# The order of the expert tiles on TensorE in a fused embedding, attention and mixture-of-experts layer

## The chip, the cores and the metric

One core of a Trainium2 chip runs the whole kernel. The metric is the device time of one execution in microseconds (us). Engines are named as in the profile: PE (TensorE matmul), PEld (its weight loads), DVE (VectorE), ACT (ScalarE), POOL (GpSimd), SP (SyncE, which only issues transfers here).

## The reference

The input is 16 batches of 256 token numbers. Three parts follow each other:

```python
h = tok(x, conv_w)                        # sum of three gathered rows: the token before, this one, the next
h = h + attn(layernorm(h), W_qk, W_v, b_v)
h = h + ffn(layernorm(h), Wr, br, Wgate, bgate, W1, W3, W2)
# ffn, for each of 16 experts e, over all 4096 tokens xf; tw is zero but for the chosen experts
out = out + tw[:, e:e+1] * ((silu(xf @ W1[e]) * (xf @ W3[e])) @ W2[e])
```

The model width is 128, the hidden width 512. A token has at most four experts with a weight that is not zero (two groups, two experts in each).

## The kernel before

**Chunks.** The 4096 tokens are cut into 8 chunks of 512. The front part of a chunk is: gather of the embedding rows (POOL), `embed`, layer norm, attention (two batches, `b` = 0 and 1), routing, and `send`, in which POOL scatters every token's normalised row up to four times, one region of DRAM for each expert. 16 `send` transfers belong to a chunk.

**Tiles.** The expert part works on tiles of 128 sent rows of one expert, 143 in all, in stages of 16 tiles; the last stage has 47. SP loads a tile (`load_rows`), with RING = 4 places. Then, for a tile t: `transpose_xs` (PE), `copy_xsT` (ACT) and `low_of_xs` (DVE), which split the transposed rows into a high and a low part in float32r; `gate` and `up`, three products each over 512 columns (high by high, high by low, low by high); `silu` (ACT, L566) into `hid`; `hidden` (DVE, L876 and L879), which multiplies `hid` by the weight and by `up_bank`; `transpose_hid` (PE, L1126), four transposes; their copies into `hidT` (ACT, L571 and L575); `down` (PE, L1136), four float32 products that the profile counts as eight; `copy_y` (ACT, L587); and `add` (POOL, L434), which adds the rows to `sums` in DRAM by an indirect transfer.

**Order.** Every engine has its own program, written out in full: for k in FIRST to LAST (-3 to 6), for s in 0 to 15, a `tile_begin`, then the front work of that step, then a `tile_end`. Step s of stage k works around tile t = 16(k-1) + s - 8; front work of chunks k+3 (embedding, scores), k+2 (attention, `route`) and k+1 (choosing the experts, `count_places`, `send`) hangs on fixed values of s. The step indices from t = 88 to 142 have no front work; they are called the tail here. On PE a step t is `gate(t+1)`, `transpose_hid(t)`, `find_weights(t+2)`, `transpose_xs(t+2)`, `up(t+1)`, the front work, `down(t)`. On DVE it is `hidden(t+1)`, `low_of_xs(t+2)`, front work. On ACT it is the low copy of `hidT` for t, `silu(t+1)`, the high copy, `copy_xsT(t+2)`, front work, `copy_y(t)`. POOL runs `add(t-1)`, then two sends in steps 0 to 3 or one in steps 8 to 15, and in steps 12 and 15 the gathers of chunk k+4 (for k up to 3).

**What holds a stage back.** The first `load_rows` of a stage waits for all sends of its chunk, and SP issues it with its step t = 16(k-1) - 4, which is s = 4. In stage k = 6 SP also stores 16 tiles of padding, four in each of steps 9 to 12, behind `regions_ready`; the last eight sends of chunk 7 come after step 15 without an `add` between them.

**Buffers.** `hidden(t)` waits until `add(t-4)` has landed, since it writes the ring place `add_to[t % 4]`. `low_bank` and `high_bank` take the first and second half of the transposed `hid`. `xT` and `qT` are one tile each for the attention part. The last two of eight pieces of the expert weights are loaded into space that two early chunks use for gathered rows (`taps_at`), so SP waits for their last reader at k = -1, s = 12.

## Time and profile before

| | |
|---|---|
| median of 3 runs | 728.11 us (725.92 to 728.58) |
| profiled execution | 727.81 us, of which 726.1 us are the span from first to last instruction |
| PE busy | 571.5 us (79%) |
| DVE, ACT, POOL busy | 333.8, 339.4, 388.6 us |
| mean granted TensorE clock | 0.915 |
| first `gate` | 143.49 us into the span |
| tail | from 508.47 us; last `add` issued at 702.43 us |

Busy times overlap, so they don't add up to the span. An engine that is idle costs nothing unless the chain of waits passes through it. PE's ends are modelled, so starts are safer than ends.

### The profile page before, as it was taken

To read this page: it belongs to the slowest core of one execution; us is meant where nothing else is said; L and a number is where in the kernel's file an instruction comes from. 1 tells how busy PE (TensorE), PEld (TensorE's weight loads), DVE (VectorE), ACT (ScalarE), POOL (GpSimd) and SP (SyncE) were. 2 spreads that over 40 slices of the span, in tenths; PEclk is the share of its full clock that TensorE was granted. 3 is DMA by queue.
4 is the path that set the end of the run, shared out by engine and by line. 5 is a ranking of instruction groups with operands and counts; after the bars stand their busy time and mean duration, and the time that the engine had idled before them with its cause. 6 is when DMAs were issued, how large, how long until landed. Compare 5 with 4: busy or idle time off the path is not lost.

```text
span 726.1 us, 14136 instructions
## 1 busy us (share of the span) xinstructions
PE 571.5 (79%) x3373; PEld 478.7 (66%) x3373; DVE 333.8 (46%) x1242; ACT 339.4 (47%) x961; POOL 388.6 (54%) x328
## 2 busy tenths in 40 slices
PE   3753646499789888988898998897799999999960
PEld 2542434378668776877686777776577777777740
DVE  2278566445365537445644644542433223323313
ACT  2465534254565546554656554544344444444430
POOL 7200746447656764776466567666744444444440
PEclk9677576689999999999999999999999999999995
DMA  6980621214333423333333333345333323233329
GB/s 201 405 257 14 223 75 59 80 39 83 69 59 56 93 53 59 78 74 57 59 55 57 69 56 65 60 73 105 61 41 43 44 41 44 40 44 41 43 35 331
DMA packets 65259, 62.45 MB, mean 86 GB/s; under 512 B 9120, under 2 KB 54432, under 8 KB 65184
## 3 DMA queue, kind: packets, MB, share of 16 engines
q0 software_dynamic: 26736, 25.19, 21.4%
q1 hardware_dynamic: 37296, 34.27, 15.8%
q10 hardware_dynamic: 1152, 2.10, 0.8%
q8 instruction: 35, 0.57, 0.4%
q14 instruction: 40, 0.33, 0.2%
HBM read 33.92 MB, written 27.60 MB: 85 GB/s over the span
## 4 chain that ended last, share of the span: by engine, by line
PE 39%; DVE 19%; issue 13%; POOL 11%; DMA 6%; ACT 5%; SPq 4%; DVEq 3%; POOLq 0%; ACTq 0%
PE bank L1104 9%; DVE hid L879 7%; PE bank L1106 7%; PE bank L1105 6%; PE bank L1126 6%; POOL sent L420 6%; POOL sums L434 3%; PE bank L1136 3%; DVE xsT L868 3%; POOL taps L411 2%; DVEq L872 2%; DMA taps<-embedding,ids_sb 2%; PE bank L1100 2%; DMA sums<-y,add_to 1%; ACT L566 1%
## 5 line engine op out<-in xcount | busy, mean ns | idle before, releaser
L434 POOL DMA_INDIRECT sums<-y,add_to x143 | 224.7, 1571 | 189.8 <-ACT y L587 102.5
L879 DVE SCALAR_TENSOR_TENSOR hid<-hid,xs,bank 128x512 f32<-128x512 f32 x143 | 106.9, 748 | 267.6 <-PE bank L1106 231.9
L420 POOL DMA_INDIRECT sent<-rows,send_to x128 | 126.4, 988 | 112.5 <-DVE send_to L818 74.4
L1104 PE MATMUL bank<-w_high,xsT 128*128 x286 | 141.5, 495 | 39.8 <-DVE xsT L868 39.0
L1136 PE MATMUL bank<-w_sb,hidT 128*128 x1144 | 164.4, 286 | 6.9 <-ACT hidT L575 6.5
L1136 PEld LDWEIGHTS bank<-w_sb,hidT 128*128 128x128 f32 x1144 | 154.8, 193 | 19.8 <-issue 8.9
L571 ACT COPY hidT<-bank 128x256 f32<-128x256 f32 x143 | 53.2, 372 | 154.5 <-PE bank L1126 150.9
L1106 PE MATMUL bank<-w_high,xsT 128*128 x286 | 115.2, 403 | 0.0
L1105 PE MATMUL bank<-w_low,xsT 128*128 x286 | 115.1, 403 | 0.0
L1104 PEld LDWEIGHTS bank<-w_high,xsT 128*128 128x128 f32 x286 | 55.3, 193 | 61.1 <-issue 61.0
L587 ACT COPY y<-bank 128x128 f32<-128x128 f32 x143 | 37.9, 265 | 113.9 <-PE bank L1136 113.9
L1126 PE MATMUL bank<-wide,hid 128*128 128x128 f32 x572 | 88.1, 277 | 0.0
L1126 PEld LDWEIGHTS bank<-wide,hid 128*128 128x128 f32 x572 | 73.3, 144 | 20.2 <-issue 1.2
L566 ACT ACTIVATE hid<-bank 128x512 f32<-128x512 f32 x143 | 85.5, 598 | 0.6 <-issue 0.2
L1106 PEld LDWEIGHTS bank<-w_high,xsT 128*128 128x128 f32 x286 | 55.2, 193 | 12.7
L1105 PEld LDWEIGHTS bank<-w_low,xsT 128*128 128x128 f32 x286 | 56.0, 196 | 0.2
L575 ACT COPY hidT<-bank 128x256 f32<-128x256 f32 x143 | 52.5, 367 | 0.0
L579 ACT CAST xsT<-bank 128x128 fp32r<-128x128 f32 x143 | 40.7, 285 | 6.9 <-PE bank L1100 6.9
L1100 PE MATMUL bank<-wide,xs 128*128 128x128 f32 x143 | 40.0, 280 | 4.9 <-DMA xs<-sent 4.9
L868 DVE TENSOR_TENSOR xsT<-bank,xsT 128x128 fp32r<-128x128 f32 x143 | 40.6, 284 | 0.2 <-ACT xsT L579 0.2
L411 POOL DMA_INDIRECT taps<-embedding,ids_sb x32 | 32.1, 1004 | 12.1 <-issue 8.8
L876 DVE CAST add_to<-xs 128x1 int32<-128x1 f32 x143 | 21.9, 153 | 33.5 <-issue 15.8
(166 smaller groups left out, 621.4 us busy)
## 6 DMA issues: line engine op xcount, KB each, us to landing
xs<-sent SPq DMA_DIRECT2D x143, 72.5 KB
w_raw<-w SPq DMA_DIRECT2D x16, 512.0 KB, 10.1
w_sb<-w SPq DMA_DIRECT2D x8, 512.0 KB, 12.1
w_raw<-sums SPq DMA_DIRECT2D x16, 256.0 KB, 5.7
sums<-y,add_to POOLq DMA_INDIRECT x143
sums<-y SPq DMA_DIRECT2D x1, 2048.0 KB, 18.6
sums<-h SPq DMA_DIRECT2D x8, 256.0 KB, 2.5
sent<-rows,send_to POOLq DMA_INDIRECT x128
```

What stands on the lines that cost most here:

```text
L420: nc.gpsimd.indirect_dma_start(out=sent[:, :], out_offset=bass.IndirectOffsetOnAxis(ap=send_to_of[:, c % 2, s, t:t + 1], axis=0), in_=rows ...
L434: nc.gpsimd.indirect_dma_start(out=sums[t % 2][:, :], out_offset=bass.IndirectOffsetOnAxis(ap=add_to[:, t % RING:t % RING + 1], axis=0), i ...
L566: nc.scalar.activation(hid[:, :], gate_bank[:, :], ACT.Silu).then_inc(gated_ready, 1)
L571: nc.scalar.copy(hidT[:, 0:HID // 2], low_bank[:, 0:HID // 2]).then_inc(hidT_low, 1)
L868: tt(xsT[:, t % 2, 1, :], xs_bank[:, 0:P], xsT[:, t % 2, 0, :].bitcast(F32), ALU.subtract).then_inc(xsT_low, 1)
L879: stt(hid[:, :], hid[:, :], xs[:, t % RING, bass.ds(column, 1)], up_bank[:, :], ALU.mult, ALU.mult).then_inc(hid_ready, 1)
L1100: nc.tensor.transpose(xs_bank[:, 0:P], xs[:, t % RING, 0:D], ident).then_inc(xs_transposed, 1)
L1104: mm(to[:, :], xsT[:, t % 2, 0, :], high, start=True, stop=False)
L1105: mm(to[:, :], xsT[:, t % 2, 0, :], low, start=False, stop=False)
L1106: return mm(to[:, :], xsT[:, t % 2, 1, :], high, start=False, stop=True)
L1126: last = nc.tensor.transpose(to[:, m * P:(m + 1) * P], hid[:, at:at + P], ident)
L1136: last = mm(y_bank[:, 0:D], hidT[:, m * P:(m + 1) * P], w2_sb[:, bass.ds(weights_at[t] + m * D, D)], start=(m == 0), stop=(m == HK - 1))
```

## The change

On PE a step t becomes `gate(t+2)`, `up(t+2)`, `find_weights(t+3)`, `transpose_xs(t+3)`, front work, `down(t)`, `transpose_hid(t+1)`. `hid` gets two places, by the parity of the tile. The two PSUM banks of the transposes become one (`hid_bank`), with one copy of 512 columns. DVE takes `low_of_xs(t+3)` before `hidden(t+2)`. The steps begin at t = -3. Apart from this `xT` and `qT` move into the part of the gathered rows that is no longer needed; their space must then live until the scores are done, so three waits move from `xn_transposed` to `scores_done`.

```diff
-        gate_bank, up_bank, low_bank, high_bank, xs_bank, y_bank, front0, front1 = bank
+        gate_bank, up_bank, hid_bank, xs_bank, y_bank, front0, front1 = bank
+        def xT_of(c, b):
+            return taps_at[c][:, 2 * b, D:TAPS * D]
+        def qT_of(c, b):
+            return taps_at[c][:, 2 * b + 1, D:TAPS * D]
-        hid = sb("hid", [P, HID])
+        hid = sb("hid", [P, 2, HID])
-            return t if -2 <= t < TILES else None
+            return t if -3 <= t < TILES else None
# SP, before weight pieces 6 and 7, and POOL in gather
-                        sp.wait_ge(xn_transposed, nth(RINGED - 1, BC - 1))
+                        sp.wait_ge(scores_done, nth(RINGED - 1, BC - 1))
-                    pool.wait_ge(xn_transposed, nth(0 if c == RINGED else c - 1, b))
+                    pool.wait_ge(scores_done, nth(0 if c == RINGED else c - 1, b))
# ACT
-                act.wait_ge(high_transposed, t)
-                nc.scalar.activation(hid[:, :], gate_bank[:, :], ACT.Silu).then_inc(gated_ready, 1)
+                if t >= 2:
+                    act.wait_ge(hid_transposed, t - 1)
+                nc.scalar.activation(hid[:, t % 2, :], gate_bank[:, :], ACT.Silu).then_inc(gated_ready, 1)
+            def copy_hidT(t):
+                act.wait_ge(hid_transposed, t + 1)
                 act.wait_ge(down_done, t)
+                nc.scalar.copy(hidT[:, :], hid_bank[:, :]).then_inc(hidT_ready, 1)
...
                 if t >= 0:
-                    copy_low(t)
-                if 0 <= t + 1 < TILES:
-                    silu(t + 1)
-                if t >= 0:
-                    copy_high(t)
-                if t + 2 < TILES:
-                    copy_xsT(t + 2)
+                    copy_hidT(t)
+                if 0 <= t + 2 < TILES:
+                    silu(t + 2)
+                if t + 3 < TILES:
+                    copy_xsT(t + 3)
# DVE
-                if 0 <= t + 1 < TILES:
-                    hidden(t + 1)
-                if t + 2 < TILES:
-                    low_of_xs(t + 2)
+                if t + 3 < TILES:
+                    low_of_xs(t + 3)
+                if 0 <= t + 2 < TILES:
+                    hidden(t + 2)
# PE
             def transpose_hid(t):
                 pe.wait_ge(hid_ready, t + 1)
+                pe.wait_ge(hidT_ready, t)
+                for m in range(HK):
+                    last = nc.tensor.transpose(hid_bank[:, m * P:(m + 1) * P], hid[:, t % 2, m * P:(m + 1) * P], ident)
+                last.then_inc(hid_transposed, 1)
             def down(t):
                 pe.wait_ge(y_ready, t)
+                pe.wait_ge(hidT_ready, t + 1)
...
+                if 0 <= t + 2 < TILES:
+                    gate(t + 2)
+                    up(t + 2)
+                if t + 3 < TILES:
+                    find_weights(t + 3)
+                    transpose_xs(t + 3)
+
+            def tile_end(t):
...
+                if t >= 0:
+                    down(t)
                 if 0 <= t + 1 < TILES:
-                    gate(t + 1)
...
+                    transpose_hid(t + 1)
```

## Rows read from the trace of the kernel before

**Rows 1.** By windows, 50 us of the tail: sum, busy us (instructions) of PE, PEld, DVE, ACT, POOL, granted clock, DMA
```profile
600.00:650.00 50.00, 46.41 (x277) 38.81 (x277) 15.25 (x44) 22.75 (x73) 22.86 (x15) 1.00 0.31 42
```

**Rows 2.** Instructions in order of time, one tail step: start, us, engine, line
```profile
600.24 0.49 PE L1104 MATMUL bank<-w_high,xsT 128*128 x1 [0.23 <-DVE xsT L868]
...
602.27 1.16 PE L1136 MATMUL bank<-w_sb,hidT 128*128 x8
...
602.58 0.75 DVE L879 SCALAR_TENSOR_TENSOR hid<-hid,xs,bank 128x512 f32<-128x512 f32 x1 [2.35 <-PE bank L1106]
603.24 0.28 DVE L868 TENSOR_TENSOR xsT<-bank,xsT 128x128 fp32r<-128x128 f32 x1
...
603.50 0.15 DVE L876 CAST add_to<-xs 128x1 int32<-128x1 f32 x1
...
603.66 0.49 PE L1104 MATMUL bank<-w_high,xsT 128*128 x1 [0.23 <-DVE xsT L868]
...
604.01 1.55 POOL L434 DMA_INDIRECT sums<-y,add_to  x1 [1.88 <-ACT y L587]
```

**Rows 3.** Chain of waits, a step in which PE never waits: start, us, what
```profile
362.54 0.23 PE bank L1104
...
363.23 0.44 PE bank L1126 x4
...
365.57 0.89 PE bank L1136 x8
```

**Rows 4.** ACT in order of time: a copy as wide as `copy_hidT`
```profile
365.60 0.58 ACT L555 COPY transposed<-bank 128x512 f32<-128x512 f32 x1 [0.81 <-PE bank L1074]
```

**Rows 5.** Chain of waits: the last add until it has landed; the first tile load
```profile
702.43 3.31 DMA sums<-y,add_to
...
140.06 1.87 DMA xs<-sent
```

**Rows 6.** PE in order of time: first `gate` product of step 6 of stages 3 to 5
```profile
277.12 0.49 PE L1104 MATMUL bank<-w_high,xsT 128*128 x1
...
345.68 0.49 PE L1104 MATMUL bank<-w_high,xsT 128*128 x1 [0.34 <-DVE xsT L868]
...
410.54 0.49 PE L1104 MATMUL bank<-w_high,xsT 128*128 x1 [0.35 <-DVE xsT L868]
```

**Rows 7.** The same at steps 2 and 9 of stage 4
```profile
330.22 0.77 PE L1104 MATMUL bank<-w_high,xsT 128*128 x1
...
358.57 0.50 PE L1104 MATMUL bank<-w_high,xsT 128*128 x1 [0.44 <-DVE xsT L868]
```

**Rows 8.** Stage 5: POOL's add of step 2 and last send, SP's first load behind it
```profile
396.35 1.59 POOL L434 DMA_INDIRECT sums<-y,add_to  x1 [1.33 <-ACT y L587]
...
403.98 0.96 POOL L420 DMA_INDIRECT sent<-rows,send_to  x1 [0.30 <-issue]
...
407.29 0.34 SPq L348 DMA_DIRECT2D xs<-sent  x1
```

**Rows 9.** ACT in step 7 of stage 4: the table load before L566
```profile
351.62 1.28 ACT L566 ACT_TABLE_LOAD   x1
```

**Rows 10.** Stage 3: POOL's add of step 12, and PE's second embed, behind the last gather
```profile
301.58 1.57 POOL L434 DMA_INDIRECT sums<-y,add_to  x1 [0.30 <-issue]
...
321.42 0.70 PE L978 MATMUL bank<-taps,wide 128*128 128x256 f32 x2 [1.50 <-DMA taps<-embedding,ids_sb]
```

**Rows 11.** PE: first `gate` product of t = 80 and t = 91
```profile
478.01 0.49 PE L1104 MATMUL bank<-w_high,xsT 128*128 x1 [0.25 <-DVE xsT L868]
...
524.62 0.49 PE L1104 MATMUL bank<-w_high,xsT 128*128 x1 [0.25 <-DVE xsT L868]
```

**Rows 12.** SP's issue of weight piece 6, the last scores, ACT's wait for the piece
```profile
79.40 0.82 SPq L330 DMA_DIRECT2D w_raw<-w  x2
...
82.13 1.06 PE L1064 MATMUL bank<-xT,qT 128*128 128x256 f32 x2
...
84.94 1.14 ACT L560 CAST w_high<-w_raw 128x512 fp32r<-128x512 f32 x2 [2.95 <-DMA w_raw<-w]
```

More of the change, by code:

```diff
@@ L75, in sem @@
             return ctx.enter_context(nc.semaphore(name))
-        bank = [ctx.enter_context(nc.psum_tensor(f"bank{n}", [P, 512], F32)) for n in range(8)]
-        gate_bank, up_bank, low_bank, high_bank, xs_bank, y_bank, front0, front1 = bank
+        bank = [ctx.enter_context(nc.psum_tensor(f"bank{n}", [P, 512], F32)) for n in range(7)]
+        gate_bank, up_bank, hid_bank, xs_bank, y_bank, front0, front1 = bank
         sent = nc.dram_tensor("sent", [SENT_ROWS, REC], F32, kind="Internal").ap()
@@ L545, in copy_xT @@
                 act.wait_ge(xn_transposed, nth(c, b))
-                act.wait_ge(scores_done, nth(c, b) - 1)
-                nc.scalar.copy(xT[:, :], front0[:, 0:SEQ]).then_inc(xT_ready, 1)
+                nc.scalar.copy(xT_of(c, b), front0[:, 0:SEQ]).then_inc(xT_ready, 1)
             def copy_qT(c, b):
                 act.wait_ge(q_done, nth(c, b))
-                nc.scalar.copy(qT[:, :], front0[:, 0:SEQ]).then_inc(qT_ready, 1)
+                nc.scalar.copy(qT_of(c, b), front0[:, 0:SEQ]).then_inc(qT_ready, 1)
             def copy_x2T(c):
@@ L564, in silu @@
                 act.wait_ge(gate_done, t + 1)
-                act.wait_ge(high_transposed, t)
-                nc.scalar.activation(hid[:, :], gate_bank[:, :], ACT.Silu).then_inc(gated_ready, 1)
-            def copy_low(t):
-                act.wait_ge(low_transposed, t + 1)
+                if t >= 2:
[3 more added lines that the diff above has]
+                act.wait_ge(hid_transposed, t + 1)
                 act.wait_ge(down_done, t)
-                nc.scalar.copy(hidT[:, 0:HID // 2], low_bank[:, 0:HID // 2]).then_inc(hidT_low, 1)
-            def copy_high(t):
-                act.wait_ge(high_transposed, t + 1)
-                nc.scalar.copy(hidT[:, HID // 2:], high_bank[:, 0:HID // 2]).then_inc(hidT_high, 1)
+                nc.scalar.copy(hidT[:, :], hid_bank[:, :]).then_inc(hidT_ready, 1)
             def copy_xsT(t):
                 act.wait_ge(xs_transposed, t + 1)
+                if t >= 2:
+                    act.wait_ge(up_done, t - 1)
                 nc.scalar.copy(xsT[:, t % 2, 0, :], xs_bank[:, 0:P]).then_inc(xsT_high, 1)
@@ L878, in hidden @@
                 dve.wait_ge(gated_ready, t + 1)
-                stt(hid[:, :], hid[:, :], xs[:, t % RING, bass.ds(column, 1)], up_bank[:, :],
+                stt(hid[:, t % 2, :], hid[:, t % 2, :], xs[:, t % RING, bass.ds(column, 1)], up_bank[:, :],
                     ALU.mult, ALU.mult).then_inc(hid_ready, 1)
@@ L1046, in project @@
                 pe.wait_ge(xT_ready, nth(c, b))
-                mm(front0[:, 0:SEQ], wqk_sb[:, :], xT[:, :], start=True, stop=True).then_inc(q_done, 1)
+                xT = xT_of(c, b)
+                mm(front0[:, 0:SEQ], wqk_sb[:, :], xT, start=True, stop=True).then_inc(q_done, 1)
                 if c == 0:
@@ L1062, in score @@
                 pe.wait_ge(qT_ready, nth(c, b))
+                xT, qT = xT_of(c, b), qT_of(c, b)
                 mm(front0[:, 0:P], qT[:, 0:P], xT[:, 0:P], start=True, stop=True)
-                mm(front0[:, P:3 * P], qT[:, P:], xT[:, :], start=True, stop=True).then_inc(scores_done, 1)
+                mm(front0[:, P:3 * P], qT[:, P:], xT, start=True, stop=True).then_inc(scores_done, 1)
             def transpose_x2(c):
@@ L1121, in transpose_hid @@
                 pe.wait_ge(hid_ready, t + 1)
-                for to, copied, done in ((low_bank, hidT_low, low_transposed), (high_bank, hidT_high, high_transposed)):
-                    pe.wait_ge(copied, t)
-                    for m in range(HK // 2):
-                        at = (0 if to is low_bank else HID // 2) + m * P
-                        last = nc.tensor.transpose(to[:, m * P:(m + 1) * P], hid[:, at:at + P], ident)
-                    last.then_inc(done, 1)
+                pe.wait_ge(hidT_ready, t)
+                for m in range(HK):
+                    last = nc.tensor.transpose(hid_bank[:, m * P:(m + 1) * P], hid[:, t % 2, m * P:(m + 1) * P], ident)
+                last.then_inc(hid_transposed, 1)
             def down(t):
                 pe.wait_ge(y_ready, t)
+                pe.wait_ge(hidT_ready, t + 1)
                 for m in range(HK):
-                    if m == 0:
-                        pe.wait_ge(hidT_low, t + 1)
-                    elif m == HK // 2:
-                        pe.wait_ge(hidT_high, t + 1)
                     last = mm(y_bank[:, 0:D], hidT[:, m * P:(m + 1) * P],
@@ L1142, in tile_begin @@
                     return
-                if 0 <= t + 1 < TILES:
-                    gate(t + 1)
-                if t >= 0:
-                    transpose_hid(t)
-                if t + 2 < TILES:
-                    find_weights(t + 2)
-                    transpose_xs(t + 2)
-                if 0 <= t + 1 < TILES:
-                    up(t + 1)
-            def tile_end(t):
-                if t is not None and t >= 0:
-                    down(t)
+                if 0 <= t + 2 < TILES:
[5 more added lines that the diff above has]
+            def tile_end(t):
+                if t is None:
+                    return
+                if t >= 0:
+                    down(t)
+                if 0 <= t + 1 < TILES:
+                    transpose_hid(t + 1)
             for k in range(FIRST, LAST + 1):
```

12 lines of the change are left out of this document (4 added, 8 removed).

## The prediction

> **What bounds the kernel now.** The page shows PE as the busiest engine at 79%, so I read first where PE waits. The query by windows gives 93% busy PE and 46% POOL in the tail, at a granted clock of 1.00 [rows 1]. The instructions of one tail step, in order of time, then show what the missing share is [rows 2]. A step takes 603.66 - 600.24 = 3.42 us (3.43 over the tail). PE's `down` starts at 602.27; the next `gate` starts only when DVE's low part, started at 603.24, is done at 603.52. DVE had waited for `up`, multiplied `hid`, and only then split `xs`. So each tail step runs around a loop, `gate`, transposes, `up`, L879, L868, `gate`, and not at PE's own speed.
>
> PE's own speed is in the chain of waits, in a step with so much front work that PE never waits [rows 3]: 3 x 0.23 for `gate`, as much for `up`, 0.44 for four transposes, 0.11 for the fifth (the gap to `up`; a quarter of the four), 0.89 for `down`. That makes 1.40 + 0.44 + 0.11 + 0.89 = 2.84 us. The loop costs 0.59 us a tile in the tail.
>
> In the stages with front work a tile takes over 4 us (65 to 69 us for 16 tiles [rows 6]). There three other things are late at times: ACT, with table loads of 1.28 us in steps 6 and 7 (the second of stage 4 [rows 9]); POOL, whose adds, sends and gathers run without a pause from step 12 to step 0 [rows 10]; and the last send of a stage [rows 8]. A faster PE meets these.
>
> **The tail after the change.** Let a step begin with `gate(t+2)` at 0. `up` starts at 0.70 to 0.78 and ends by 1.65, `transpose_xs` is issued at 1.5, ACT's copy starts near 1.8, DVE's low part near 2.15 (ACT's 0.28 and a 0.1 hand-over), and is done at 2.45. PE may start the next `gate` 0.14 later (this hand-over stands in the rows too [rows 2]), at 2.6, earlier than 2.84. `hidden(t+2)` is now behind the low part: cast at +0.26 [rows 2], L879 from 2.6 to 3.35. The next `up` needs it at 2.84 + 0.70 = 3.54. This loop by itself, `up` to `up`, is 0.70 for `up`, 0.31 for the fifth transpose until it is written (0.11, and 0.2 as the estimate of the part of a product's 0.49 beyond its 0.23), 0.38 for ACT's copy up to DVE, 0.41 for the low part and the cast, 0.75 and 0.14: 2.69 us. `copy_hidT` is one copy of 512 columns, priced by a copy of that shape at 0.58 us [rows 4]; it ends near 0.8 and `down` asks for it at 1.5. POOL needs 1.85 us a tile. So PE is the limit, at 2.84 us, but the covers are thin (0.15 to 0.25 us). If the hand-overs in front of L879 are 0.4 us longer, a step costs 3.1.
>
> From the first regular step, t = 91 at 524.62 [rows 11], to the issue of the last add at 702.43 [rows 5] is 177.8 us. After: `gate(142)` is now in step 140, so 49 steps x 2.84 = 139.2, and from there 2.8 for step 140, then `down(141)`, four transposes, a copy, `down(142)`, `copy_y` and the hand-over, nearly nothing overlapped: 4.9. Sum 146.9. **Gain 30.9.** The end bound of 3.1 would give 49 x 0.26 = 12.7 less.
>
> **The adds.** `hidden(t+2)` in step t waits for `add(t-2)`, one tile less of slack. `down(t-2)` starts at 1.6 of its step, the add is issued 1.74 later [rows 2], and lands 3.31 after that [rows 5]: 6.65. It is needed at 2 x 2.84 + 2.43 = 8.1. Cover 1.4 us.
>
> **The stages.** The pipeline is one tile deeper but the sends end where they did. `transpose_xs` of a stage's first tile moves from step 6 to step 5. From the add of step 2 to the last send are 7.63 us, 3.31 more to SP's load [rows 8], 1.87 until it landed [rows 5]. The add is issued about 0.1 after step 2 begins (`y` is copied ahead of the four transposes now), so the tile is there at 12.9 to 13.0, and `down` and the transposes bring step 6 to 14.3. PE alone would be there at 13.0. Before it took 345.68 - 330.22 = 15.46 [rows 6, 7]: gain 1.1, not 2.4.
> Steps 6 to 9 hang on ACT: copies and `silu`, then load, square root, `copy_y`, `copy_hidT`, load, `silu`, `copy_xsT` in one row [rows 9]. By the order of ACT step 8 can't begin before 7.15, and with L540's rows and DVE's front work step 9 at 10.85, against 12.89 [rows 6, 7]: gain 2.0. Steps 9 to 12: PE is nearly full already, gain 0.35. Steps 12 to 0: from POOL's add at 301.58 to the embed at 321.42 everything is POOL's and the gather's landing [rows 10]; only the earlier `y` counts, gain 0.3. Step 1 waits for ACT's table load and copies as before, gain 0.7.
> That is 4.5 of the 68.6 us from step 6 of stage 3 to that of stage 4 [rows 6], the same for the stage before, which has the same work, and 2.3 for stage 1, which has no steps 6 to 9 before it. From step 6 of stage 4 to that of stage 5 (64.9) there are no gathers: 2.35 for steps 6 to 12, 1.3 for steps 12 to 0, then 2.35, as ACT's and DVE's work around step 0 and the sends still bind: 6.0. In stage 5 POOL needs 3.17 us a step from 8 to 15 (1.88 and 1.29 [rows 8]) where PE alone would need some 3, so it goes from 67.5 us [rows 6, 11] to 62.1: 5.4. From t = 80 to 91 (46.6 us [rows 11]) SP's sixteen padding stores, DVE's long table and nine sends in a row hold everything; SP's loads are asked for one step earlier, and this costs 1.2. Sum: 2.3 + 9.0 + 6.0 + 5.4 - 1.2 = **21.5 gained**.
>
> **The start.** Weight pieces 6 and 7 now wait for the scores, which end 3.8 us after SP's issue of before (82.13 + 1.06 - 79.40); ACT already waits 2.95 us for them [rows 12]. Its next work is a shadow of gathers, but these transfers now collide with the gather of chunk 3. Between 0 and 4 us, I take 1.0. The first tiles: DVE's front work of step 5 falls behind the first `low_of_xs`: 0.6. Costs **1.6**. Using `taps` for `xT` and `qT` removes one wait that never bound; gathers of chunk 4 and later wait for scores two steps older than they are. Nothing.
>
> The rule that speaks for more: the Trainium skill, page "TensorE: Matmul & The Clock Gate", Part 1, says PE runs at half clock by default and activity lifts it. The slow product of 0.77 us at 330.22 against 0.49 at 345.68 [rows 6, 7] agrees: PE had waited before it. By the rule a busier PE would lose fewer such products, some 0.7 us in each of four stages, 3 us more gain; by the rows the wait in step 1 stays, and the sends bind behind it anyway, so nothing. I take nothing.
>
> **Sum.** 727.8 (profiled execution, span 726.1) - 30.9 - 21.5 + 1.6 = 677.0 us. The median of the runs is 0.3 above the profiled one: 677.3, said as 677.
>
> **Rivals.**
> (1) *The stages give nothing.* The deeper pipeline meets sends, gathers and table loads a tile sooner, and each of the gains of 1 to 2 us above is a difference of two hand-made chains. For it: POOL's unbroken rows, and the first load that comes only 3.31 us after the last send. Against: ACT's and DVE's front work is waited for directly in steps 6 to 9. Time 677 + 20 = 697.
> (2) *The tail is limited by DVE's order*, low part before `hidden`, at 3.1 us. For it: covers of 0.15 us. Against: the same two hand-overs run at 0.1 to 0.14 now. Time 677 + 12.7 = 690, with a slip in the stages 693.
> (3) *The stages give all of PE's spare time*: sends and gathers come sooner too, since POOL's adds start sooner. 1.3 more in each of four passes from step 2 to 6, 1.9 in each of three from 12 to 1: 666.
> (4) *Slower: the adds bind.* If an add takes L from issue to landing, the tail's period is at least (L + 0.91) / 2. It passes 2.84 at L = 4.75 us and 3.43 at 5.9; all of the gain is gone, stages included, at a period of 3.8, that is L = 6.7 us, twice the 3.31 seen. For it: adds follow each other 20% faster, and two are in flight. Against: 3.31 was seen once, with an idle queue, but the tail's adds start a constant 1.74 us after `down`, so none waits now, and the DMA share is 0.31 [rows 1]. At L = 7 the period is 3.95: 727.8 + 49 x 0.52, less 20 in the stages: 733.
>
> **Chances.** Forecast 0.55 (its own range 668 to 690), (1) 0.17, (2) 0.10, (3) 0.12, (4) 0.06. A change below 0.5% (3.6 us) is no change for this measurement. Of (4) two thirds end slower, the rest near no change or just faster. Faster 0.94, same 0.02, slower 0.04. The range takes in (1), (2) and (3) with their spread: 662 to 702.
>
> **What would show it.** In the tail: `gate` starts 2.84 us apart, PE 97% busy or more, no idle of L1104 behind L868; L879 starting 2.6 after `gate`. Idle before L1100, released by the load of xs, once in each stage, 1 to 2 us. Step 12 to the second embed still about 20 us. An idle DVE L876 released by the sums' transfer would speak for (4), idle before `up` behind L879 for (2). The forecast is wrong if the tail's step isn't within 0.1 of 2.84, or if the stages gain less than 15 or more than 28 us.

## The result and the profile after

The changed kernel took 723.45 us (median of 12 runs, 720.50 to 725.55), the kernel before 728.98 us (12 runs, 725.03 to 732.12). The ratio is 0.9926, with a 95% interval of 0.9905 to 0.9947: faster by 0.7%. The prediction was 677.0 us with a range of 662 to 702. The sign was right, the size was not, and the time lies outside the range. The profiled execution took 721.28 us, with a span of 719.6 us. All executions counted in this document are fast ones, save one of four of the kernel called "pads spread" (701.25 us), which its ratio leaves out as slow.

The page of the kernel after shows PE hardly busier than before (81% for 79%). These are its busy times, the chain that ended last, and three groups: count, busy us and mean ns, then the idle time just before them.

```profile
PE 582.6 (81%) x3373; PEld 450.4 (63%) x3373; DVE 348.6 (48%) x1242; ACT 357.4 (50%) x819; POOL 387.8 (54%) x328
...
PE 40%; POOL 17%; issue 16%; DVE 10%; DMA 9%; SPq 4%; ACT 4%; DVEq 1%; POOLq 0%; ACTq 0%
...
L868 DVE TENSOR_TENSOR xsT<-bank,xsT 128x128 fp32r<-128x128 f32 x143 | 41.7, 292 | 196.9 <-ACT xsT L581 195.4
...
L1102 PE MATMUL bank<-wide,xs 128*128 128x128 f32 x143 | 43.0, 301 | 14.2 <-DMA xs<-sent 12.0
L876 DVE CAST add_to<-xs 128x1 int32<-128x1 f32 x143 | 22.0, 154 | 64.7 <-issue 62.2
```

The line to look at is the last. A cast of 154 ns has 64.7 us of idle DVE in front of it, 62.2 of them "issue": DVE waited for nothing that the profile shows. Register loads have no rows, and one stands there. The kernel of before has 15.8 us of it over the whole span, but hardly any in its tail, where the cast runs at once [rows 2]. The same group from 530 to 690 us, before and then after:

```profile
L876 DVE CAST add_to<-xs 128x1 int32<-128x1 f32 x47 | 7.2, 154 | 0.7 <-issue 0.6
```

```profile
L876 DVE CAST add_to<-xs 128x1 int32<-128x1 f32 x48 | 7.4, 154 | 20.9 <-issue 20.9
```

I read the start of every step from the first `gate` product, in both traces, and took differences before rounding (us; t is the tile of `down` in the step):

| | before | after | gained | forecast |
|---|---|---|---|---|
| start of step 0 | 147.9 | 154.2 | -6.3 | -1.6 |
| step 0 to step 80 | 330.1 | 319.0 | 11.1 | 22.7 |
| 80 to 91 | 46.6 | 49.0 | -2.3 | -1.2 |
| 91 to the end of the span | 201.5 | 197.5 | 4.0 | 30.9 |
| span | 726.1 | 719.6 | 6.5 | 50.8 |

Of the 44.3 us that are missing, 26.9 are the tail's, 12.7 the stages', 4.7 the start's. The windows view of the tail of the kernel after, with the columns of [rows 1]:

```profile
600.00:650.00 50.00, 49.59 (x281) 36.04 (x280) 17.47 (x44) 25.48 (x59) 23.28 (x15) 1.00 0.31 43
```

PE is 99% busy here where it was 93%, and yet does 281 products in 50 us for 277, and POOL 15 adds for 15. PE's ends are modelled, and here they seem to fill waits of tenths of a us: what was forecast as the sign of a tail at PE's pace ("97% busy or more") is no sign of it. The count of products is. One step of this tail, in order of time:

```profile
602.88 0.15 DVE L876 CAST add_to<-xs 128x1 int32<-128x1 f32 x1 [0.43 <-issue]
...
603.06 0.48 PE L1106 MATMUL bank<-w_high,xsT 128*128 x1
603.09 0.75 DVE L879 SCALAR_TENSOR_TENSOR hid<-hid,xs,bank 128x512 f32<-128x512 f32 x1
...
603.34 0.59 ACT L575 COPY hidT<-bank 128x512 f32<-128x512 f32 x1 [0.17 <-PE bank L1126]
...
603.97 0.47 PE L1106 MATMUL bank<-w_high,xsT 128*128 x1
...
604.82 0.14 PEld L1102 LDWEIGHTS bank<-wide,xs 128*128 128x128 f32 x1 [0.36 <-issue]
604.85 0.30 PE L1102 MATMUL bank<-wide,xs 128*128 128x128 f32 x1
...
605.07 1.13 PE L1133 MATMUL bank<-w_sb,hidT 128*128 x8
605.19 0.27 ACT L581 CAST xsT<-bank 128x128 fp32r<-128x128 f32 x1 [0.56 <-PE bank L1102]
605.49 0.29 DVE L868 TENSOR_TENSOR xsT<-bank,xsT 128x128 fp32r<-128x128 f32 x1 [1.65 <-ACT xsT L581]
...
606.21 0.15 DVE L876 CAST add_to<-xs 128x1 int32<-128x1 f32 x1 [0.42 <-issue]
```

`up` starts at 603.97, 0.88 after L879 did, and that is the loop which the prediction drew: `up`, fifth transpose, ACT's copy, low part, cast, L879, `up`. In a regular step (single ones take up to 3.76) it takes 0.88 + 0.34 + 0.30 + 0.72 + 0.21 + 0.88 = 3.33 us, not 2.69. Two of its terms are at fault. From the low part to the cast are 0.72 us (0.26 before [rows 2]). And `up` to the fifth transpose takes 0.88 where its three products take 0.70, with 0.36 us of "issue" before the transpose's weights. In the code, a register is loaded in each of these two places: `column`, at the head of `hidden`, and the place of the tile's weights in `find_weights`, between `up` and `transpose_xs`.

### The profile page after: what moved, and what is told of

Read it like the earlier page. It is cut to its first block, busy times and chain, and to the rows that moved or that the text cites. A ratio compares the mean times of both kernels' runs of the same rounds, so it can differ in the third digit from the quotient of the medians.

```text
span 719.6 us, 14134 instructions
## 1 busy us (share of the span) xinstructions
PE 582.6 (81%) x3373; PEld 450.4 (63%) x3373; DVE 348.6 (48%) x1242; ACT 357.4 (50%) x819; POOL 387.8 (54%) x328
## 4 chain that ended last, share of the span: by engine, by line
PE 40%; POOL 17%; issue 16%; DVE 10%; DMA 9%; SPq 4%; ACT 4%; DVEq 1%; POOLq 0%; ACTq 0%
PE bank L1133 11%; POOL sent L424 9%; PE bank L1106 7%; POOL sums L438 5%; PE bank L1107 5%; PE bank L1108 5%; PE bank L1126 4%; PE bank L1102 3%; DMA sums<-y,add_to 3%; POOL taps L415 2%; DMA taps<-embedding,ids_sb 2%; DVE hid L879 2%; DMA xs<-sent 1%; DMA sent<-rows,send_to 1%; DMA w_raw<-sums 1%
## 5 line engine op out<-in xcount | busy, mean ns | idle before, releaser
L1133 PE MATMUL bank<-w_sb,hidT 128*128 x1144 | 160.2, 284 | 1.9 <-ACT hidT L575 1.7
L1106 PE MATMUL bank<-w_high,xsT 128*128 x286 | 135.1, 472 | 18.3 <-DVE xsT L868 8.6
L1133 PEld LDWEIGHTS bank<-w_sb,hidT 128*128 128x128 f32 x1144 | 140.8, 193 | 10.3 <-issue 3.0
L868 DVE TENSOR_TENSOR xsT<-bank,xsT 128x128 fp32r<-128x128 f32 x143 | 41.7, 292 | 196.9 <-ACT xsT L581 195.4
L1108 PE MATMUL bank<-w_high,xsT 128*128 x286 | 114.2, 399 | 0.0
L879 DVE SCALAR_TENSOR_TENSOR hid<-hid,xs,bank 128x512 f32<-128x512 f32 x143 | 106.9, 747 | 12.9 <-issue 3.8
L575 ACT COPY hidT<-bank 128x512 f32<-128x512 f32 x143 | 83.9, 587 | 22.9 <-PE bank L1126 22.6
L1126 PE MATMUL bank<-wide,hid 128*128 128x128 f32 x572 | 86.3, 274 | 0.0
L581 ACT CAST xsT<-bank 128x128 fp32r<-128x128 f32 x143 | 38.0, 266 | 88.2 <-PE bank L1102 88.2
L1126 PEld LDWEIGHTS bank<-wide,hid 128*128 128x128 f32 x572 | 67.8, 143 | 0.0
L1102 PEld LDWEIGHTS bank<-wide,xs 128*128 128x128 f32 x143 | 20.2, 141 | 58.6 <-issue 40.6
L1102 PE MATMUL bank<-wide,xs 128*128 128x128 f32 x143 | 43.0, 301 | 14.2 <-DMA xs<-sent 12.0
L876 DVE CAST add_to<-xs 128x1 int32<-128x1 f32 x143 | 22.0, 154 | 64.7 <-issue 62.2
```

Of the source, the lines that this page charges most:

```text
L575: nc.scalar.copy(hidT[:, :], hid_bank[:, :]).then_inc(hidT_ready, 1)
L879: stt(hid[:, t % 2, :], hid[:, t % 2, :], xs[:, t % RING, bass.ds(column, 1)], up_bank[:, :], ALU.mult, ALU.mult).then_inc(hid_ready, 1)
L1102: nc.tensor.transpose(xs_bank[:, 0:P], xs[:, t % RING, 0:D], ident).then_inc(xs_transposed, 1)
L1106: mm(to[:, :], xsT[:, t % 2, 0, :], high, start=True, stop=False)
L1108: return mm(to[:, :], xsT[:, t % 2, 1, :], high, start=False, stop=True)
L1126: last = nc.tensor.transpose(hid_bank[:, m * P:(m + 1) * P], hid[:, t % 2, m * P:(m + 1) * P], ident)
```

## The experiments

All ratios are to the kernel before on the same chip; in brackets behind a ratio stands its 95% interval. Steps and rows come from one profiled execution of each kernel, times and ratios from all its runs.

**Two registers.** Three kernels are the changed one with the loads moved, and nothing else. The first loads DVE's `column` ahead of the low part, the second has PE's `find_weights` ahead of `gate`, the third does both.

```diff
# e1_column_first (DVE)
+                column = column_of(t + 2) if 0 <= t + 2 < TILES else None
                 if t + 3 < TILES:
                     low_of_xs(t + 3)
                 if 0 <= t + 2 < TILES:
-                    hidden(t + 2)
+                    hidden(t + 2, column)
# e2_weights_first (PE)
+                if t + 3 < TILES:
+                    find_weights(t + 3)
                 if 0 <= t + 2 < TILES:
                     gate(t + 2)
                     up(t + 2)
                 if t + 3 < TILES:
-                    find_weights(t + 3)
                     transpose_xs(t + 3)
```

> The changed kernel with one edit on DVE: the register load of the tile's column stands before low_of_xs(t+3), no longer behind it. Theory A (the tail is a loop hidden - up - transpose_xs - ACT copy - low part - column load - cast - hidden of 3.33 us, and 0.46 us of it is that load, which used to run under L879): cast follows the low part by about 0.26 instead of 0.72, the tail's step falls from 3.34 to about 2.88 us, and the kernel by 50 x 0.46 = 23 us in the tail and some in the stages, to about 698. Rival B (the adds bind): the step stays at 3.34 and the cast now waits for a landing. Rival C (PE's own register load in find_weights binds): the step falls by at most 0.1.

> The changed kernel with one edit on PE: find_weights(t+3) stands before gate(t+2), no longer between up(t+2) and transpose_xs(t+3). Theory A: up to transpose_xs is 0.88 us now where three products need 0.70, as the register load sits between them; that part of the loop falls by 0.15 to 0.18, the tail's step to about 3.17, the kernel by 8 to 9 us, to 715. Rival C (PE's load is the whole of the loss): the step falls to 2.84 and the kernel to about 698. Rival B (adds): no change.

> Both edits: the column load before low_of_xs and find_weights before gate. Theory A: the loop is 3.33 - 0.46 - 0.18 = 2.69, under PE's own 2.84, so the tail's step is 2.84 to 2.87 and PE has no idle time there; the kernel takes about 723 - 25 - 4 in the stages = 694. Rival B (adds): the step stays above 3.3.

| | median | ratio | mean tail step |
|---|---|---|---|
| after | 723.45 | 0.9926 [0.9905, 0.9947] | 3.38 |
| column first | 698.39 | 0.9579 [0.9543, 0.9615] | 2.87 |
| weights first | 712.78 | 0.9774 [0.9742, 0.9806] | 3.22 |
| both | 694.83 | 0.9542 [0.9503, 0.9582] | 2.84 |

The tail step is the mean over the steps 100 to 139. The column's load alone is worth 25 us, PE's alone 11, and together they give 29, as PE itself is the limit at 2.84. The same step of the third kernel, in order of time (its lines from L876 on stand two or three lower):

```profile
592.03 0.39 PE L1109 MATMUL bank<-w_high,xsT 128*128 x1
...
592.72 0.27 PE L1105 MATMUL bank<-wide,xs 128*128 128x128 f32 x1
...
593.02 0.27 ACT L581 CAST xsT<-bank 128x128 fp32r<-128x128 f32 x1 [0.20 <-PE bank L1105]
593.32 0.29 DVE L868 TENSOR_TENSOR xsT<-bank,xsT 128x128 fp32r<-128x128 f32 x1 [1.80 <-ACT xsT L581]
593.53 0.14 DVE L878 CAST add_to<-xs 128x1 int32<-128x1 f32 x1
...
593.61 0.75 DVE L881 SCALAR_TENSOR_TENSOR hid<-hid,xs,bank 128x512 f32<-128x512 f32 x1
```

`up` to fifth transpose is 0.69, low part to cast 0.21, cast to multiplication 0.08. The loop is 0.69 + 0.30 + 0.30 + 0.21 + 0.08 + 0.88 (from after) = 2.46 us, below PE's 2.84, and so the next `up` starts 1.25 us behind L881 (594.86) and no longer waits. The changed kernel without these two loads in the loop does what was forecast for the tail: from t = 91 to the end of the span 171.2 us, 30.3 less than before, for a forecast of 30.9. The kernel as a whole is still 18 us above the 677 that were forecast. Of the 16.1 us missing in its profiled execution (34.7 gained for 50.8), 5.4 are the start's, 7.6 lie in steps 0 to 80, 2.5 in 80 to 91 and 0.6 in the tail.

**DVE in the order of before.** The changed kernel with `hidden` ahead of the low part.

```diff
-                if t + 3 < TILES:
-                    low_of_xs(t + 3)
                 if 0 <= t + 2 < TILES:
                     hidden(t + 2)
+                if t + 3 < TILES:
+                    low_of_xs(t + 3)
```

> The changed kernel with DVE's order put back: hidden(t+2) before low_of_xs(t+3), the rest of the change kept. Theory A: L879 no longer waits for transpose_xs and ACT; column load and cast run while DVE idles. The loop is gate - up - L879 - low part - gate: 1.09 + 0.66 + 0.42 from up to the next gate, 0.70 to up again, 2.87 us; the tail's step is about 2.87 and the kernel near 696 to 700. If instead PE itself is slower in the new order than 2.84 (its register load between up and transpose_xs costs 0.15 in any case), the step is about 3.0. Rival B (adds): 3.34 stays.

It took 703.93 us, 0.9652 [0.962, 0.9684], with a tail step of 2.99, where I had expected 2.87 and 696 to 700 us. The load is out of the way again, and most steps take 2.89. The lines of DVE from 560 to 680 us show a new wait:

```profile
L879 DVE SCALAR_TENSOR_TENSOR hid<-hid,xs,bank 128x512 f32<-128x512 f32 x38 | 28.4, 748 | 33.4 <-PE bank L1108 33.1
...
L876 DVE CAST add_to<-xs 128x1 int32<-128x1 f32 x38 | 5.8, 154 | 38.5 <-DMA sums<-y,add_to 38.5
```

The cast waits 38.5 us for the landing of `add(t-4)`, a wait that nothing shows in the kernel after: in this order the cast comes so early that it mostly runs 3.3 to 3.5 us behind the start of that add, where after has 6.1. So the add's 3.31 us [rows 5] is its usual time at this load too. But of the 43 casts from t = 100 on, nine run later than that, by up to 5.27 us:

```profile
598.18 1.55 POOL L438 DMA_INDIRECT sums<-y,add_to  x1 [1.34 <-ACT y L589]
...
603.45 0.15 DVE L876 CAST add_to<-xs 128x1 int32<-128x1 f32 x1 [2.86 <-DMA sums<-y,add_to]
```

Behind a usual landing L879 still waits for PE (33.1 us in 38 steps), so the wait of the cast costs nothing. Behind this late one L879 follows the cast by 0.22, and the step takes 4.02 us. A second kernel gave `add_to` eight places, which moves the wait to `add(t-8)`:

```diff
-        add_to = sb("add_to", [P, RING], I32)
+        add_to = sb("add_to", [P, 2 * RING], I32)
-                if t >= RING:
-                    dve.wait_ge(added[t % 2], added_by(t - RING))
+                if t >= 2 * RING:
+                    dve.wait_ge(added[t % 2], added_by(t - 2 * RING))
```

> The changed kernel with hidden(t+2) before low_of_xs(t+3) and eight places of add_to, so that hidden waits for the add of eight tiles before. With four places this order took 2.99 us a step in the tail, and casts waited for landings. Theory O (the adds' landing costs that order 0.12 us a step): the step is 2.85 to 2.88 and the kernel 5 to 7 us under the 704 of four places. Rival P (PE's register load between up and transpose_xs costs it): the step stays at 2.99.

It took 697.21 us, 0.9559 [0.9539, 0.9578]; the two kernels ran on different chips, so I compare the ratios. The waits are gone:

```profile
L876 DVE CAST add_to<-xs 128x1 int32<-128x1 f32 x36 | 5.5, 153 | 2.7 <-issue 0.6
```

The step is 2.90 us on the mean, for 2.85 to 2.88 expected, and now the loop of before without its transposes, `gate` 600.40, `up` 601.20, and then:

```profile
602.21 0.75 DVE L879 SCALAR_TENSOR_TENSOR hid<-hid,xs,bank 128x512 f32<-128x512 f32 x1 [1.72 <-PE bank L1108]
602.87 0.28 DVE L868 TENSOR_TENSOR xsT<-bank,xsT 128x128 fp32r<-128x128 f32 x1
...
603.29 0.49 PE L1106 MATMUL bank<-w_high,xsT 128*128 x1
```

This loop gives the 2.89 of both kernels. The adds bind, as rival (4) has it, but only in this order of DVE, and in the tail only in the steps in which one lands late: these make the difference of 0.09 us a step there. In all the eight places give 6.7 us.

**The start.** The kernel before, with the one wait of SP ahead of weight pieces 6 and 7 moved from `xn_transposed` to `scores_done`; then the third kernel above with `xT` and `qT` of the first three chunks in a place of their own and the old wait. The place is free until the weights are split, so the splitting of pieces 6 and 7 waits for the scores instead.

```diff
# b1_late_weights
-                        sp.wait_ge(xn_transposed, nth(RINGED - 1, BC - 1))
+                        sp.wait_ge(scores_done, nth(RINGED - 1, BC - 1))
# e6_early_xT
+        early = [within(f"{n}_early", EARLY_FROM + i * SEQ, [P, SEQ]) for i, n in enumerate(("xT", "qT"))]
-            return taps_at[c][:, 2 * b, D:TAPS * D]
+            return early[0][:, :] if c < RINGED else taps_at[c][:, 2 * b, D:TAPS * D]
...
+                if p >= EARLY_PIECES:
+                    act.wait_ge(scores_done, nth(RINGED - 1, BC - 1))
...
-                        sp.wait_ge(scores_done, nth(RINGED - 1, BC - 1))
+                        sp.wait_ge(xn_transposed, nth(RINGED - 1, BC - 1))
```

> The kernel before with one edit: SP's issue of weight pieces 6 and 7 waits for the scores of chunk 2, batch 1, as in the change, no longer for its transposes. Theory D (half of the 6.3 us that the first tiles lose is this wait: the pieces then collide with the gathers of chunk 3): the step t = 0 begins at 150 to 151 instead of 147.9 and the kernel takes 2 to 3.5 us more, 731 to 732.5. Rival E (all of the loss comes from the new order of the first tiles): no change, 729.

> On top of both early register loads: for chunks 0 to 2 xT and qT lie in space of the split weights that is free until then, so SP's issue of pieces 6 and 7 waits for the transposes again. Theory D: the first step comes 2 to 3.5 us sooner, and the kernel takes 691.5 to 693. Rival E: no change, 695.

The first took 731.82 us for 729.3, 1.0043 [1.002, 1.0067]: 3 us lost. The second took 692.69, 0.9488 [0.9446, 0.9529]; its step 0 starts at 152.3 where the third kernel's does at 154.8. The intervals of these two overlap, and one trace against another proves little here: the first `gate` starts anywhere from 146.55 to 149.36 in the nine traces in which SP waits for the scores. But in the five in which it waits for the transposes (before, early `xT`, the one copy, and the last two kernels of the stages) it starts from 143.49 to 146.97, on the mean 2.65 us sooner, and ACT's wait for piece 6 is 2.95 to 3.29 us in all of these five and 6.09 to 7.27 in all of those nine. SP's and ACT's rows in the kernel after answer to [rows 12]:

```profile
81.41 0.82 SPq L335 DMA_DIRECT2D w_raw<-w  x2
...
87.33 1.14 ACT L563 CAST w_high<-w_raw 128x512 fp32r<-128x512 f32 x2 [6.41 <-DMA w_raw<-w]
```

SP issues 2.0 us later, ACT's split waits 6.41 us instead of 2.95, and POOL's first send of the next chunk starts at 115.29 instead of 112.25. The "shadow of gathers" in which the prediction hid most of this isn't to be seen.

**The stages.** Four kernels build on the one with both registers first. The first spreads the sixteen padding stores over steps 8 to 15, two in each. The second moves the tiles a step later against the front work (LAG 9 for 8). The third has both of these and the early `xT`, and the fourth adds to it the gathers in steps 11 and 14 instead of 12 and 15.

```diff
# e7_lag9
-LAG = 8
+LAG = 9
# e5_pads_spread
-                    if k == LAST and 9 <= s < 13:
-                        if s == 9:
+                    if k == LAST and 8 <= s < 16:
+                        if s == 8:
                             sp.wait_ge(regions_ready, 1)
-                        for e in range((s - 9) * 4, (s - 8) * 4):
+                        for e in range((s - 8) * 2, (s - 7) * 2):
                             pad(e)
# e9_gathers_sooner
-                    if s in (12, 15) and k >= -1 and chunk(k + 4) is not None:
-                        gather(k + 4, (12, 15).index(s))
+                    if s in (11, 14) and k >= -1 and chunk(k + 4) is not None:
+                        gather(k + 4, (11, 14).index(s))
```

> On top of both early register loads: the sixteen padding stores of SP stand two in each of steps 8 to 15 of stage 6, no longer four in each of steps 9 to 12. Theory F (the loads of tiles 86 to 89 are late behind those stores, and PE waits 3 to 5 us for them at t = 84 to 86): these waits go, and as the nine sends hang on y(86), what follows moves up too: 3 to 5 us off, to 690 to 692. Rival G (the sends and DVE's long table bind whatever PE does): no change, 695.

> On top of both early register loads: LAG = 9 instead of 8, so each stage's tiles run one step later against the front work, and transpose_xs of a stage's first tile is back in step 6. Theory H (the last send binds steps 2 to 6 at about 14.3 us in stages 2 to 5, one to two us over what PE alone needs): 1 to 2 us off in each of four or five stages, and one step more of 2.84 in the tail: 3 to 5 us off, to 690 to 692. Rival J (table loads and DVE's front work bind those steps too, the waits for xs only stand in for them): no gain, and the extra step costs up to 3 us: 695 to 698.

> Both early register loads, the padding stores two a step, xT and qT of chunks 0 to 2 in the split weights' space, LAG = 9. If the gains are apart (3 at the start, 4 at the stores, 10 by the lag, of 695), the kernel takes 678 to 682. If the nine sends and DVE's long table bind behind the stores once the lag is 9, the stores give nothing more: 682 to 684.

> The same, and POOL issues the gathers of chunk k+4 in steps 11 and 14 instead of 12 and 15. Theory M (from step 12 to the second embed of step 0 stages 1 to 3 are bound by POOL's row of adds, sends and gathers, so every faster PE only waits longer there: 8.1, 8.5, 9.5 to 11.1 us of step 0 in the kernels so far): step 0 of stages 2 to 4 gets 2 to 3 us shorter, 6 to 9 us in all, to 671 to 675. Rival N (ACT's and DVE's work around step 0 binds next to it): at most 1 us a stage.

| | median | ratio | step 0 to 80 |
|---|---|---|---|
| both registers first | 694.83 | 0.9542 [0.9503, 0.9582] | 315.1 |
| pads spread | 690.5 | 0.9469 [0.9425, 0.9513] | 315.4 |
| LAG 9 | 684.76 | 0.94 [0.9359, 0.9441] | 308.3 |
| all three | 677.93 | 0.929 [0.9261, 0.9318] | 308.1 |
| and gathers sooner | 668.96 | 0.9158 [0.9124, 0.9192] | 298.9 |

(With LAG 9 I count steps by their front work, so the tile is one lower.) Lengths of some steps of stage 3 show where the stages go (us):

| step | 0 | 1 | 2 | 3 | 4 | 5 | 6 | 7 | 8 | 9 | 12 | 15 |
|---|---|---|---|---|---|---|---|---|---|---|---|---|
| before | 8.19 | 6.14 | 4.80 | 3.43 | 3.51 | 3.43 | 4.27 | 4.80 | 3.76 | 3.73 | 3.73 | 3.44 |
| after | 8.53 | 4.96 | 3.84 | 2.85 | 4.02 | 4.39 | 3.45 | 3.97 | 3.57 | 4.18 | 4.05 | 3.64 |
| both first | 11.10 | 4.97 | 3.86 | 2.85 | 3.49 | 4.91 | 3.62 | 3.31 | 3.64 | 3.78 | 3.73 | 2.83 |
| LAG 9 | 11.21 | 4.96 | 3.84 | 2.85 | 3.50 | 3.12 | 3.95 | 3.38 | 3.60 | 3.78 | 3.73 | 2.84 |
| gathers sooner | 7.96 | 4.96 | 3.84 | 2.85 | 3.50 | 3.12 | 4.17 | 3.33 | 3.59 | 3.79 | 3.72 | 2.84 |

Step 5 is where PE waits for the stage's first tile. By the lines of 145 to 525 us, PE waited for tile loads 12.0 us after the change and 20.2 with both registers first. These are the same lines with LAG 9, then with the gathers sooner as well:

```profile
L1105 PE MATMUL bank<-wide,xs 128*128 128x128 f32 x99 | 27.9, 282 | 8.3 <-DMA xs<-sent 8.3
```

```profile
L1111 PE MATMUL bank<-wide,xs 128*128 128x128 f32 x102 | 28.6, 281 | 2.1 <-DMA xs<-sent 1.9
```

So the faster the tiles, the longer PE stands before the load, until PE comes to the stage's first tile one step later. I had expected 690 to 692 us of LAG 9 and it gave 684.76. Step 5 loses its wait, 1.4 to 1.8 us in each of stages 2 to 4 and 4.1 in stage 5 (7.18 to 3.13). The expectation charged the step that is added at the end, 3.1 us in the trace, and overlooked that front work and tiles meet a tile sooner at the start: step 0, counted by its front work, begins at 151.8 for 154.8. These two cancel. The kernel with all three took 677.93 us, just under the 678 to 682 expected of gains that add up; for the padding stores and the early `xT` alone the intervals touch those of their neighbours, and this kernel against the one with LAG 9 is what shows the two together.

Step 0 is the other place. Its second `embed` hangs on the last gather, at the end of POOL's row of adds and sends, and a faster PE comes to it sooner and waits longer. These are PE's waits there in stage 4, first with everything but the gathers, then with them a step sooner, and behind each the view by windows of the stretch of that `embed`, with the columns of [rows 1]:

```profile
313.72 1.22 PE L987 MATMUL bank<-taps,wide 128*128 128x256 f32 x2 [2.95 <-DMA taps<-embedding,ids_sb]
```

```profile
313.70:317.20 3.50, 3.48 (x10) 2.94 (x11) 0.00 (x0) 0.00 (x0) 1.95 (x2) 0.51 0.43 82
```

```profile
307.14 0.70 PE L987 MATMUL bank<-taps,wide 128*128 128x256 f32 x2 [1.91 <-DMA taps<-embedding,ids_sb]
```

```profile
307.10:309.00 1.90, 1.86 (x11) 1.71 (x12) 0.90 (x2) 0.02 (x1) 1.59 (x2) 1.00 0.23 14
```

Step 0 falls by 3.0, 3.3 and 2.7 us in stages 2, 3 and 4: 9 us of 677.93. Two things are in it. The second `embed` starts 1.0 to 1.6 us sooner in its step, 3.9 us in all. And it takes 1.85 us at a granted clock of 1.00 instead of 3.5 at 0.51, the lower of the two levels, 4.9 us in all. Behind the waits of 2.8 to 3.0 us that these kernels have there, the clock was at the lower level in 12 of 20 cases; behind waits of 0.35 to 2.4 us, in none of 22. No run changed the wait alone. Where the table has 11.1 or 11.2 for step 0, some 1.6 us are of this kind. One run of each of the two kernels had nearly the same mean clock (0.914 and 0.912); they took 674.95 and 671.83 us, 3.1 apart.

**The one copy.** The kernel before, with the four transposes into one bank and one copy of 512 columns, placed where its low copy is.

```diff
-            def copy_low(t):
...
+            def copy_hidT(t):
+                act.wait_ge(high_transposed, t + 1)
                 act.wait_ge(down_done, t)
-                nc.scalar.copy(hidT[:, 0:HID // 2], low_bank[:, 0:HID // 2]).then_inc(hidT_low, 1)
+                nc.scalar.copy(hidT[:, :], low_bank[:, :]).then_inc(hidT_high, 1)
```

> The kernel before with one part of the change alone: the four transposes of hid go to one bank and are copied once, 512 columns, in front of silu. Theory K (this part costs nothing of note): the one copy ends some 0.22 us after the first of the two did, and silu had 0.1 to 0.25 us to spare before up is done, so the tail's step stays within 3.43 to 3.5 and the kernel within 727 to 735. Rival L (the one copy is a price of the change, hidden in its result): the step grows by 0.1 us or more, the kernel by over 7.

It took 770.23 us, 1.0544 [1.0517, 1.0571]: 41 us slower than before, where I had expected hardly a change. One tail step of it in order of time, without PE's weight loads:

```profile
643.03 0.50 PE L1098 MATMUL bank<-w_high,xsT 128*128 x1 [0.43 <-DVE xsT L862]
...
644.46 0.59 ACT L571 COPY hidT<-bank 128x512 f32<-128x512 f32 x1 [1.55 <-PE bank L1118]
...
644.95 0.60 ACT L566 ACTIVATE hid<-bank 128x512 f32<-128x512 f32 x1
...
645.76 0.75 DVE L873 SCALAR_TENSOR_TENSOR hid<-hid,xs,bank 128x512 f32<-128x512 f32 x1 [2.81 <-ACT hid L566]
646.42 0.28 DVE L862 TENSOR_TENSOR xsT<-bank,xsT 128x128 fp32r<-128x128 f32 x1
...
646.85 0.50 PE L1098 MATMUL bank<-w_high,xsT 128*128 x1 [0.43 <-DVE xsT L862]
```

In the trace of before, behind a `gate` at 600.24 [rows 2]:

```profile
601.44 0.37 ACT L571 COPY hidT<-bank 128x256 f32<-128x256 f32 x1 [1.14 <-PE bank L1126]
...
601.72 0.60 ACT L566 ACTIVATE hid<-bank 128x512 f32<-128x512 f32 x1
```

The copy starts 1.43 us after `gate`, when all four transposes are written, instead of 1.20 after it when two are. `silu` stands behind it on ACT, and starts 1.92 after `gate` instead of 1.48. So the multiplication, released by `up` in before, is now released by `silu`, and the step is 3.82 us. In the changed order the same copy starts 0.28 us after `gate`, ahead of anything that ACT has to do for the loop; the next `copy_xsT` waits for PE (0.56 us) and not for it, so it costs the tail nothing.

## Why the prediction was wrong

**The step that failed** is the term of the tail's loop from the low part to L879: "cast at +0.26 [rows 2], L879 from 2.6 to 3.35", part of "0.41 for the low part and the cast". The 0.26 is a row of before, where L868 follows L879 at once and waits for nothing. The load of `column` has no row; as the cast starts at once there, it must have run under L879 and L868. After the change L868 is the instruction that waits, for ACT; the load stands behind it in DVE's program and does not run during that wait, and 0.72 us pass up to the cast, 0.93 to L879. With the load ahead of L868 they are 0.21 and 0.29. By e1 this term alone holds 25 us. The Trainium skill, page "Perfetto Trace Analysis", section "Sequencer-only Instruction (DRAIN, etc)", says that an instruction which the sequencer carries out itself occupies it through its wait, and only then is the next one fetched; the trace agrees with it if the wait ahead of L868 is such an instruction, which no run here shows by itself.

**The second term** is "0.70 for `up`". PE's register for the next tile's weights is loaded between `up` and the fifth transpose. In before it stands behind the four transposes, whose products cover it; now it stands behind an `up` that has waited for L879, and 0.18 us of the load are exposed. Together: 0.52 and 0.18 more, ACT's hand-over 0.05 less, and 2.69 becomes 3.33.

The prediction had named the place. "The covers are thin", it said, "if the hand-overs in front of L879 are 0.4 us longer, a step costs 3.1", and gave this 0.10 as rival (2). The hand-over was 0.52 longer with the other 0.18 on top, and it came out at 3.33 in a regular step, past that rival's bound. The prediction names neither load, though both are in the code: they were priced at nothing by not being seen. The loop was the right one, and what would mark it, idle before `up` behind L879, is what the trace shows (8.0 us over the span); the size of two of its terms was not.

**PE's own pace** was right. With the two loads moved the step is 2.84 us, and the tail gains 30.3 for 30.9. Steps 3 and 14 of the stages show the same 2.84 already in the kernel after.

**The stages** gained 11.1 to t = 80 and not 22.7. By the prediction's own parts, in us:

| | gained | forecast |
|---|---|---|
| step 0 of stage 1 to step 6 of stage 2 | 2.3 | 2.3 |
| to step 6 of stage 3 | 3.0 | 4.5 |
| to step 6 of stage 4 | 2.9 | 4.5 |
| to step 6 of stage 5 | 2.6 | 6.0 |
| to t = 80 | 0.2 | 5.4 |

The last part is the worst. It gained 1.2 us up to t = 72 and lost 1.0 behind it; with both registers first it gains 3.4 and loses 1.7, and there step 5 of stage 6 takes 8.77 us for 3.44, as PE waits for that stage's first tile. The prediction gave this part to POOL's pace and has no wait for a tile in it. Point by point, in stage 3: steps 6 to 8 gained 1.84 (forecast 2.0 for ACT's table loads, right), step 1 1.2 (0.7; half of it is the clock's, see below). Steps 9 to 11 lost 0.1 (forecast 0.35 gained) and steps 12 to 15 gained nothing (0.3). Steps 2 to 5 gained 0.1 here and 0.3 in stage 4, not 1.1, and step 0, which the forecast had at no change, cost 0.3. In steps 4, 9, 12 and 15, 0.3 to 0.8 us go to the same two loads, as the row "both first" shows. Step 5 waits for the first load of the stage, as forecast, but for longer. POOL's and PE's rows of stage 4 in the kernel after:

```profile
328.96 1.60 POOL L438 DMA_INDIRECT sums<-y,add_to  x1 [0.82 <-ACT y L589]
...
336.59 0.96 POOL L424 DMA_INDIRECT sent<-rows,send_to  x1 [0.30 <-issue]
...
339.68 2.54 SPq L353 DMA_DIRECT2D xs<-sent  x3
...
342.01 0.14 PEld L1102 LDWEIGHTS bank<-wide,xs 128*128 128x128 f32 x1 [1.27 <-DMA xs<-sent]
```

From the add of step 2 to the last send are the 7.63 us of [rows 8]. But the add starts 0.39 after step 2 begins (at 328.57) and not 0.1, and from SP's issue to PE are 2.3 us, not 1.87. The tile is there at 13.4 for a forecast of 12.9 to 13.0, step 6 begins at 15.1 for 14.3, and of a gain of 1.1 there remain 0.3. With both registers first, the stages give 15.1 us, and 21.8 with LAG 9.

**The start** cost 6.3 and not 1.6. SP's later issue is 3 of them by b1. The other 3 come in the first steps, where two tiles have their `gate` and `up` ahead of step 0 instead of one: from the first `gate` (143.49 before, 146.55 after) to step 0 are 4.4 and 7.6 us. The forecast took the shorter end of this deeper pipeline into the tail's 30.9 and charged the start only 0.6 for it. That is read from the trace; no run has tested it alone.

**Step 80 to 91** cost 2.3 for a forecast of 1.2, by the steps around SP's padding stores. With these spread the time falls by 4 us in e5, and in its trace steps 80 to 91 take 45.5 us for 50.3 with both registers first. How much of that is the stores' stays open: with eight places of `add_to` and the stores as they were, these steps take 45.7 us.

**The adds** (rival 4) did not bind after the change, right. Rival (1), stages that give nothing, and (3), stages that give all, both fall: they gave half, and of that near a half by the clock.

**The clock.** The prediction weighed fewer slow products as 3 us of gain and took nothing; this was wrong. In stages 2 to 4 of the profiled execution of before the clock falls to the lower level between steps 1 and 2, behind PE's wait ahead of the transposes of `probs`. The prediction took this wait to stay; the changed kernel waits 1.59 us there instead of 2.13, and its clock stays at 1.00. Stage 4, before and then after:

```profile
328.40 0.52 PE L997 MATMUL bank<-wide,probs 128*128 128x128 f32 x3 [2.13 <-ACT h L508]
```

```profile
329.00:331.00 2.00, 2.00 (x10) 1.90 (x9) 0.57 (x3) 0.70 (x2) 0.03 (x1) 0.50 0.29 78
```

```profile
326.97 0.52 PE L997 MATMUL bank<-wide,probs 128*128 128x128 f32 x3 [1.59 <-ACT h L512]
```

Steps 1 and 2 together take 10.9 us in each of these three stages before, and 9.33 in the two stages of b1 (the old order, late weights) that keep the clock. So 1.6 us a stage, at least 4.8 of the 11.1 us, are the clock's. (In stage 5, step 1 takes 5.72 us at a mean clock of 0.70 before and 4.03 at 1.00 after.) All eleven kernels in the changed order wait 1.6 us there and keep the clock in all 33 cases; the three in the old order wait 2.1 to 2.3 and lose it in six of nine. The other way round, the longer waits of step 0 lose it in some of the faster kernels, as shown above. The mean over the span hides this: it is 0.929 after, and 0.918, 0.893 and 0.912 in the three kernels of 694.83, 677.93 and 668.96 us. Within one kernel the runs with the higher mean are the faster ones, by some 1.8 us for 0.01 over the 33 runs of the kernel before, which makes up much of the spread. The tail's gains have nothing of it: there the granted clock is 1.00 before, after and with both registers first.

## What to carry to other kernels

When a waiting instruction is moved ahead of others in an engine's program, list what stands behind it, the register loads too: they have no row in a profile, cost nothing while they run under a long instruction, and showed 0.5 us (DVE) and 0.18 us (PE) a tile where they followed one that waits. Idle time "<-issue" in front of a short instruction is where to look, and loading the register ahead of the wait cost nothing here. Price a loop term by term with the position of each term in the new order, and test a part such as the one copy in the old order before calling it neutral: here it costs 41 us there, and nothing that the trace shows behind the reordering. Look at the clock stage by stage and not by its mean: a wait that grows or shrinks by 1 us can bring or take slow products that cost more than the wait itself.

## What the runs showed of the hardware

The load of one register on DVE, exposed, leaves 0.42 to 0.47 us of idle "<-issue" ahead of the cast in 47 of the tail's 49 tiles (0.78 and 0.79 in the two others); on PE, the load of one shows as 0.36 us before a transpose's weights, 0.18 of it beyond what the products cover. A copy of 512 columns from PSUM takes 0.59 us on ACT where two of 256 take 0.37 each; the single one is shorter in sum, and yet the later one, as it has to wait for all four transposes. The indirect add lands 3.3 to 3.5 us after its start in most steps of the tail, with nine of 43 later, up to 5.27. Behind an idle PE of 2.8 to 3.0 us the granted clock was at the lower level in 12 of 20 cases, behind 1.6 us in none of 33. The best kernel of the study, with 0.9158 of the time of before, differs from the changed one in where two registers are loaded, in the steps of the front work against the tiles, in the steps of gathers and padding, and in the place of `xT` and `qT` of the first three chunks; it does the same arithmetic in the same instructions.
